# A cross-attention pipeline of two layers: later transposed scores, maxima split in PSUM, queries three units ahead, all phases written out

## The edit

All phases are written out one by one; the loops (`walk`, `Fori`) that ran 16 of the phases are gone. The phase lists of all engines are new:

- The transposed scores lie `LAG = 14` groups behind the scores instead of 12. In phase t, TensorE computes groups 2 to 7 of unit t-2 in steps 0 to 5, and groups 0 and 1 of unit t-1 in steps 6 and 7.
- `transpose_max` comes ahead of `project_qk`. The copy of the maxima into 96 columns (L529) is gone: 32 rows are split. The rest after the first part stays in PSUM (`rest_ps`) instead of SBUF (`max_rest`). The three rows go out in three DMAs, each as soon as its part is there.
- Queries are projected three units ahead (`AHEAD`), not two; SyncE loads a unit's stacks in the phase after its parts were stored.
- `transpose_attn` and `project_out` stand later in TensorE's list, behind steps 3 and 5, and the second half of `probs_v` closes the phase. VectorE normalises one half ahead of group 3's maximum and the other at the end, has residual and statistics between groups 6 and 7, and no longer applies them: that (`normed`) moves to GpSimd.
- Layer 0's output is written straight into `x_sb`, with no copy by DMA. Layer 1's values are put in their final place in layer 0 (`v_later`), so that layer 1's copy (L603) goes. The mask is not split any more.
- In the start-up, ScalarE issues five of the first loads, eight matmuls on zeros run at the beginning, the stack rows aren't cleared any more, and the large loads of rows and x come later. The mask's all-reduce comes behind unit 1's split in GpSimd's list.

```diff
-LOOPS = ((0, 4, 12), (1, 20, 28))
+LAG = 14
+AHEAD = 3
...
+            def load_max_rows(u):
+                slot, two = u % RING, u % 2
+                need(sp, scoresT_ready, KV * (u - RING + 1))
+                for part, step in enumerate((1, 3, 4)):
+                    sp.wait_ge(maxT_step, MAXT_STEPS * u + step)
+                    sp.dma_start(q_stack[TERM_ROWS + part:TERM_ROWS + part + 1, slot],
+                                 max_parts[:, two, part]).then_inc(max_rows_loaded[two], 16)
...
+            for t in range(-AHEAD, UNITS + 5):
                 if live(t - 1):
+                    load_max_rows(t - 1)
+                if BATCH <= t - 4 < UNITS:
+                    store_y(t - 4)
+                if live(t + 2):
+                    load_stacks(t + 2)
+                if live(t + AHEAD):
+                    store_parts(t + AHEAD)
+                b = t + 5
+                if 2 <= b < BATCH:
+                    need(sp, v_projected, b - RING + 1)
+                    load_inputs(sp, b)
...
+                nc.gpsimd.tensor_scalar(normed[:], z[:], mean_var[:, 0:1], rstd[:, 0:1],
+                                        ALU.subtract, ALU.mult).then_inc(ln_step, 1)
...
+                if 0 < t + AHEAD < UNITS:
+                    split_qk(pool, t + AHEAD)
+                if t == -2:
+                    flags()
...
+                nc.vector.tensor_copy(parts[:, 0], maxT_ps).then_inc(maxT_step, 1)
+                dve.wait_ge(maxT_step, done + 1)
+                nc.vector.tensor_tensor(rest_ps, maxT_ps, parts[:, 0], ALU.subtract).then_inc(maxT_step, 1)
+                dve.wait_ge(maxT_step, done + 2)
+                nc.vector.tensor_copy(parts[:, 1], rest_ps).then_inc(maxT_step, 1)
+                dve.wait_ge(maxT_step, done + 3)
+                nc.vector.tensor_tensor(parts[:, 2], rest_ps, parts[:, 1], ALU.subtract).then_inc(maxT_step, 1)
...
+            def transpose_attn(u):
+                pe.wait_ge(o_normed, 2 * (u + 1))
...
+            def phase(t, masked):
+                g = KV * t - LAG
```

More of the change, by code:

```diff
@@ L106, in sem, with sems @@
             return ctx.enter_context(nc.semaphore(name))
+        def sems(name, count):
+            return [sem(f"{name}{n}") for n in range(count)]
         q_scratch = nc.dram_tensor("q_scratch", (UNITS, PARTS, P, KT * L), BF16).ap()
@@ new lines, in add_bo @@
+            def add_bo(u):
+                layer, b = place(u)
+                if u == 0:
+                    pool.wait_ge(rows_loaded, 16)
+                if layer == 0 and b % X_GROUP == 0:
+                    pool.wait_ge(x_loaded[b // X_GROUP], 16)
+                if layer == 1:
+                    pool.wait_ge(ln_step, LN_STEPS * (b + 1))
+                need(pool, norm_step, NORM_STEPS * (u - 1) + 1)
+                nc.gpsimd.tensor_tensor(x_bo[:], x_sb[:, b], rows_sb[:, layer, 0:D], ALU.add).then_inc(x_bo_ready, 1)
@@ L742, in probs_v, with project_v @@
-            def probs_v(u, ru, half):
-                need(pe, exp_done, KV * u + HALF * (half + 1))
+            def project_v(b, t):
+                if live(t - 1):
+                    pe.wait_ge(maxT_step, MAXT_STEPS * t)
+                else:
+                    need(pe, v_ready, 2 * b)
+                for k in range(KT):
+                    mm = nc.tensor.matmul(v_ps, ctx_sb[:, b % RING, k], wkv_sb[:, k, 1],
+                                          start=(k == 0), stop=(k == KT - 1))
+                mm.then_inc(v_projected, 1)
@@ new lines, in transpose_max, with probs_v @@
+            def transpose_max(u):
+                pe.wait_ge(max_done, KV * (u + 1))
+                if live(u - 3):
+                    pe.wait_ge(norm_step, NORM_STEPS * (u - 3) + 1)
+                else:
+                    pe.wait_ge(v_ready, 2 * (u + 2))
+                nc.tensor.transpose(maxT_ps, row_max[:, u % 2], identf[:]).then_inc(maxT_ready, 1)
+            def probs_v(u, half):
+                layer, b = place(u)
+                pe.wait_ge(exp_done, KV * u + HALF * (half + 1))
@@ L827, in phase @@
-                if live(t - 4) and place(t - 4, loop_layer)[0] == 0:
-                    transpose_y(t - 4, r, loop_layer)
-                if now:
-                    scores(t, r, 4, masked)
-                if before:
-                    scoresT(t - 1, r1, 0, masked)
-                if ahead and layer_ahead == 0:
-                    project_v(t + 2, ra)
-                if now:
-                    scores(t, r, 5, masked)
-                if before:
-                    scoresT(t - 1, r1, 1, masked)
@@ L839, in phase @@
-                if last:
-                    probs_v(t - 2, r2, 1)
-                if now:
-                    scores(t, r, 6, masked)
-                if before:
-                    scoresT(t - 1, r1, 2, masked)
-                if now:
-                    scores(t, r, 7, masked)
-                if before:
-                    scoresT(t - 1, r1, 3, masked)
-                if last:
-                    transpose_o(t - 2, 1)
-            pe.wait_ge(ident_step, 6)
-            for t in range(FIRST_PHASE, 0):
-                phase(0, t, None, False)
+                scores(t, 4, masked)
@@ L856, in _ @@
+                scores(t, 7, masked)
+                scoresT(g + 7, masked)
+                if live(t - 2):
+                    probs_v(t - 2, 1)
+            pe.wait_ge(awake_set, 1)
+            for n in range(8):
+                nc.tensor.matmul(s_bank[n % 2][:], awake[:, 0:P], awake[:], start=True, stop=True)
+            pe.wait_ge(ident_step, 2)
+            for t in range(-AHEAD, 0):
+                phase(t, False)
             pe.wait_ge(flag_ready, 1)
@@ L858, in _ @@
             with pe.If(any_mask):
-                walk(pe, lambda turn, step, layer: phase(turn, step, layer, True), 0)
+                for t in range(UNITS + 4):
+                    phase(t, True)
             with pe.Else():
-                walk(pe, lambda turn, step, layer: phase(turn, step, layer, False), 0)
+                for t in range(UNITS + 4):
+                    phase(t, False)
 def kernel(**inputs):
```

817 lines of the change are left out of this document (337 added, 480 removed).

## The program it belongs to

```python
# x, context: (16, 128, 256); 32 query heads, 8 key/value heads, head size 8
q = hidden @ Wq + bq ; k = context @ Wk + bk ; v = context @ Wv + bv
scores = einsum('bkgld,bksd->bkgls', q, k) / sqrt(8) + mask
attn   = softmax(scores, axis=-1)
out    = einsum('bkgls,bksd->bkgld', attn, v)
out    = out.reshape(b, l, 256) @ Wo + bo
x      = out + hidden
return (x - mean(x)) * rsqrt(var(x) + 1e-6) * gamma + beta
```

## Baseline

| what | us |
|---|---|
| runs of the kernel | 409.84, 413.18, 413.09; median 413.09 |
| span of the profiled execution | 413.5 |
| TensorE busy in it | 332.6 |
| VectorE busy | 303.6 |
| GpSimd busy | 249.6 |
| ScalarE busy | 237.1 |

### Its profile

One profiled execution on the slowest core, in us unless ns is written; L12 is line 12 of the kernel. 1 busy time (PEld: TensorE's weight loads), 2 busy tenths in 40 slices (PEclk: granted clock), 3 DMA queues, 4 the chain that ended last, 5 costly groups with the idle time before them and its releaser, 6 DMA issues.

```text
span 413.5 us, 10069 instructions
## 1 busy us (share of the span) xinstructions
PE 332.6 (80%) x2688; PEld 220.3 (53%) x2688; DVE 303.6 (73%) x796; ACT 237.1 (57%) x530; POOL 249.6 (60%) x505
## 2 busy tenths in 40 slices
PE   3371478898799798979989888988888988888982
PEld 3361355665566564756646555555555655544431
DVE  4432347787669586867969899989989999997832
ACT  2210146677467475756757777766656766654760
POOL 8046505676568576666757766666666766664234
PEclk9855569999889898998989999999999999998997
DMA  7715744544635445453434333333333333331000
GB/s 203 196 35 148 177 112 131 141 131 122 154 88 152 130 131 143 124 151 95 123 108 119 106 109 105 97 116 104 100 113 106 105 110 107 105 93 35 15 29 25
DMA packets 45928, 46.44 MB, mean 112 GB/s; under 512 B 12736, under 2 KB 40640, under 8 KB 43584
## 3 DMA queue, kind: packets, MB, share of 16 engines
q1 hardware_dynamic: 45888, 45.96, 39.8%
HBM read 33.10 MB, written 9.96 MB: 104 GB/s over the span
## 4 chain that ended last, share of the span: by engine, by line
PE 35%; DMA 28%; DVE 18%; issue 11%; POOL 3%; SPq 2%; DVEq 1%; POOLq 0%
DMA q_stack<-max_parts 24%; PE oT_bank L748 9%; PE t_bank L680 8%; PE s_bank L665 8%; DVE row_max L523 5%; PE qk_bank L722 3%; DVE max_parts L546 3%; DVE max_parts L544 3%; PE o_bank L761 2%; DMA mask_sb<-mask 2%; DVE max_rest L541 2%; DMA q_scratch<-q_parts 2%; PE misc_bank L700 2%; DVE max_parts L539 2%; DVE v_ones L603 1%
## 5 line engine op out<-in xcount | busy, mean ns | idle before, releaser
L523 DVE TENSOR_REDUCE row_max<-s_bank 128x4 f32<-128x512 f32 x256 | 171.5, 681 | 68.7 <-PE s_bank L665 67.5
L436 ACT ACTIVATE probs<-t_bank 128x512 f32<-128x512 f32 x256 | 148.7, 602 | 86.7 <-PE t_bank L680 86.5
L680 PE MATMUL t_bank<-q_stack,k_stack 99*128 99x512 bf16 x256 | 102.2, 400 | 44.0 <-DMA q_stack<-max_parts 43.9
L665 PEld LDWEIGHTS s_bank<-k_stack,q_stack 96*128 96x128 bf16 x1024 | 77.4, 103 | 92.2 <-issue 44.5
L665 PE MATMUL s_bank<-k_stack,q_stack 96*128 96x128 bf16 x1024 | 106.2, 230 | 19.7 <-DMA k_stack<-k_scratch 16.5
L748 PE MATMUL oT_bank<-probs,v_ones 128*32 128x512 f32 x512 | 72.7, 642 | 0.2 <-ACT probs L436 0.2
L393 POOL TENSOR_TENSOR scaled<-normed,rows_sb 128x256 f32<-128x256 f32 x32 | 23.2, 726 | 52.8 <-DVE normed L584 52.8
L680 PEld LDWEIGHTS t_bank<-q_stack,k_stack 99*128 99x128 bf16 x256 | 25.7, 101 | 52.2 <-DMA q_stack<-max_parts 44.2
L452 ACT ACTIVATE qT<-qk_bank,bq_scaled 128x128 f32<-128x128 f32 x64 | 23.4, 366 | 49.4 <-PE qk_bank L727 29.3
L441 ACT ACTIVATE oT_sb<-oT_bank 128x512 f32<-128x512 f32 x64 | 39.1, 610 | 18.7 <-PE oT_bank L748 18.7
L236 POOL TENSOR_TENSOR q_rest<-qT,q_parts 128x256 f32<-128x256 f32 x31 | 20.9, 675 | 42.9 <-ACT q_parts L452 33.5
(11 more groups left out here) (67 smaller groups left out, 432.6 us busy)
## 6 DMA issues: line engine op xcount, KB each, us to landing
q_stack<-q_scratch SPq DMA_DIRECT2D x32, 576.0 KB
q_scratch<-q_parts SPq DMA_DIRECT2D x32, 192.0 KB, 2.5
k_stack<-k_scratch SPq DMA_DIRECT2D x32, 144.0 KB
xT_sb<-xT SPq DMA_DIRECT2D x16, 128.0 KB, 2.8
ctx_sb<-ctxT SPq DMA_DIRECT2D x16, 128.0 KB, 3.4
x_sb<-x SPq DMA_DIRECT2D x16, 128.0 KB, 2.5
x_sb<-y SPq DMA_DIRECT2D x16, 128.0 KB, 2.5
result<-y SPq DMA_DIRECT2D x16, 128.0 KB, 2.3
```

Of the source, the lines that this page charges most:

```text
L436: nc.scalar.activation(probs[:, ru % 2, kv], t_bank[kv % 2][:], ACT.Exp).then_inc(exp_done, 1)
L523: nc.vector.tensor_reduce(row_max[:, ru % 2, GROUP * kv:GROUP * (kv + 1)], s_bank[kv % 2][:].rearrange("p (g s) -> p g s", g=GROUP), AX.X, ...
L665: mm = nc.tensor.matmul(s_bank[kv % 2][:, g * S:(g + 1) * S], q_stack[0:SCORE_ROWS, ru, GROUP * kv + g], k_stack[0:SCORE_ROWS, ru, kv], st ...
L680: mm = nc.tensor.matmul(t_bank[kv % 2][:], k_stack[0:STACK_ROWS, ru, kv], q_stack[0:STACK_ROWS, ru, GROUP * kv:GROUP * (kv + 1)], start=Tr ...
```

## Expected

The maxima's DMA was the largest link before (24%); afterwards a closed VectorE-TensorE cycle through `transpose_attn` would set the phase. Start-up 52 + layer 0 160 + layer 1 154 + drain 24 = 390 us, range 369 to 404.

## On the chip

The edit saved 5.4% of the run time.

| | us | ratio to the kernel before | 95% interval |
|---|---|---|---|
| before, 4 runs | 413.13 | | |
| after, 4 runs | 389.29 (388.00 to 390.51) | 0.9455 | 0.9394 to 0.9515 |
| after once more, beside other runs of before (410.13) | 389.94 | 0.955 | 0.9451 to 0.9649 |

The medians are over all runs, while the ratios and intervals leave out runs that were more than 1.5% above the fastest of their kernel, so the two need not agree. The forecast was 390 us. The profiled execution of the kernel after has a span of 388.7 us. Its page begins so: busy times, the chain that ended last by engine, and two groups that the prediction spoke of.

What follows compares the result with a forecast made beforehand.

Steps and rivals of the forecast that it cites:

- The wait for the maxima's DMA goes with the lag: Transposed scores, needing maxima in step 6 instead of 4: layer 1's wait of 0.98 us gone, 2 us left in layer 0.
- The new cycle through `transpose_attn`: VectorE's row through `transpose_attn` to group 6's scores: closed cycle of 10.2 us, taken as 10.25 a phase in layer 1.
- 2 us of waits left in layer 0 and 10.5 a phase: Layer 0: 15 phases of 10.5 us plus 2 us of DMA waits in total, 160 us.
- `transpose_y`: Layer 0: lies in the cycle as a pair of transposes like the 0.31 us one, giving 10.5 a phase.
- projecting k and v: TensorE in layer 0: fills the idle time instead of adding to it.
- Start-up of 52: Start to unit 1's transposed maxima: 52 us instead of 60.4, bounds 44 to 60, with the all-reduce at 21.
- the order itself: Start-up, GpSimd: unit 1 split before the all-reduce, near 12 to 14 us, so its stack is ready after unit 0's groups.
- `normed` on GpSimd at 0.73: GpSimd takes over `normed` from VectorE: 0.73 us, between 0.40 and hardly over 1.45; nothing waits for it in the phases.
- the drain: End of the run, behind the last maxima: 24 us instead of 23.3.
- TensorE as the bound (369): Rival: VectorE's row is shorter than summed, phases of 9.3 and 10.2 us, 369 us in all; chance 0.20.
- Late landings (402): Rival: SyncE's queue late in layer 0, rows landing 0.7 us late on the mean, 402 us; chance 0.17.
- The three DMAs one behind the other: Rival: the maxima's three DMAs run in sequence, making the kernel slower, 436 us at phases of 12.0; chance 0.07.

Runs made afterwards that it cites:

- after_again: The changed kernel run again unchanged, beside other runs of the kernel before: 389.94 us, ratio 0.955.
- lag12: Against the changed kernel, only the lag of the transposed scores went back from 14 to 12 groups: 409.15 us, ratio 0.9884.
- dve_in: Changed kernel plus one unused VectorE statistics operation per phase, inside the row, between the maxima's split and group 1's maximum: 398.86 us, ratio 0.9757.
- dve_out: Changed kernel plus the same unused VectorE statistics operation, outside the row, ahead of group 5's maximum: 390.17 us, ratio 0.9553.
- flags_first: Changed kernel with the mask's all-reduce back ahead of unit 1's split in GpSimd's list: 385.06 us, ratio 0.9375.
- late_stats: Changed kernel with half of `probs_v` ahead of `transpose_attn`, the all-reduce off GpSimd, and statistics a phase later behind group 4's maximum: 368.50 us, ratio 0.9047.
- the first fix: Changed kernel with `transpose_attn` a step later, behind the first half of `probs_v`: 384.62 us, ratio 0.9412, where 375 to 379 us was expected.

## Review

### Why the prediction was right, and where its terms were not

- *The wait for the maxima's DMA goes with the lag: right.* No such wait is left in the layers of after's profile (one of 0.28 us in that of after_again), and lag12 shows that this is most of the gain. What the prediction mis-sized is its cost before: it saw 0.98 us in a phase and 2.92 at the longest, and took the clock of 0.94 in layer 0 only as a fact. The clock was part of the price: TensorE was busy 154.5 us in layer 0 before and 150.3 after, at 0.99, for nearly the same matmuls. Nor was the wait a steady one: five of the 15 phases took 13.2 to 15.5 us, each with such a wait of 2.0 to 2.9 and slow matmuls behind it, and the other ten 9.0 to 11.6. The longest, in the trace of before:

```profile
104.16 0.27 PE L739 MATMUL misc_bank<-identf,row_max 128*96 128x128 f32 x1
...
111.49 0.61 PE L680 MATMUL t_bank<-q_stack,k_stack 99*128 99x512 bf16 x1 [2.66 <-DMA q_stack<-max_parts]
...
113.74 1.94 PE L748 MATMUL oT_bank<-probs,v_ones 128*32 128x512 f32 x8
...
119.66 0.27 PE L739 MATMUL misc_bank<-identf,row_max 128*96 128x128 f32 x1
```

- *The new cycle through `transpose_attn`: right, and the term that decided.* Place, members and order were as summed; dve_in and dve_out show that its length sets the phase. It measured 9.88 instead of 10.2: `project_out` 0.87 to the next scores, not 1.05; the split 1.14, not 1.25; and I had rounded up to 10.25. The split was short for another reason than I gave: the slow operations of the earlier trace rows were those beside GpSimd's tensor_tensor, as shown above. Over 15 phases, with the first and last ones, 5.3 us.
- *2 us of waits left in layer 0 and 10.5 a phase: too much.* None of the waits came, and the cycle was shorter as in layer 1. `transpose_y` cost 0.27 in it (10.14 against 9.88), as I had taken. But projecting k and v, which I let fill idle time only, added 0.2 to the phases that have it. Together 5.4 us too much.
- *Start-up of 52: the step that failed.* The all-reduce was put at 21 and came at 25.96: unit 1's split begins at 14.67 and lasts 3.3, and the switch took 7.99, not 7. TensorE's first scores were put 1 us behind the all-reduce and came 5.2 behind it, at 31.14, which the trace of before could have warned of, though not settled: there they came 5.9 behind it (16.85 to 22.7), and the profile names a wait for `k_stack`. Unit 2's split was put at 30 and ran at 34.86. Together 6.5 us. And the order itself, counted as a gain, cost: flags_first shows 5 to 7.5 us in the start-up. The Trainium skill (GPSIMD Engine Reference, on instruction dispatch) has about 6 us for the first call of freshly loaded code. Taken for each switch the trace does not agree, with 7.99 in the kernel after on the way to the all-reduce, and 9.17, 8.52 and 7.21 on the way back in before, after and flags_first.
- *`normed` on GpSimd at 0.73: mis-sized.* It takes 1.22, within the bounds. Nothing waits for it in the phases, as said. In the drain it does count, with `x_bo` behind it in GpSimd's list, for which `z` of the last unit waits 2.32 us; that could be most of the 2.9 by which the drain missed; it was not tried.
- *The rivals.* TensorE as the bound (369) did not come, for the reason given there, but its terms were right: with the cycle cut, late_stats has 9.35 and 10.04 a phase against 9.3 and 10.2. Late landings (402) came in numbers only with the shorter lag, in lag12; at lag 14 no kernel has more than two in its layers, the longest 0.51 us. The three DMAs one behind the other: no sign of it at lag 14, in either way of sending them. From issue to landing they take 2.4 us in the median, where I had 3.1 for one, by the view of the tile `max_parts` in the kernel after:

```profile
DMA to landing us min/median/max: 1.8/2.4/4.7
```

The forecast hit within 1 us because two errors of +6.5 and +2.9 met two of -5.4 and -5.3; that is luck. The cases and their chances held up better than the terms.

### What to carry to other kernels

Where engines run fixed lists, look for the closed cycle: start at an instruction that waits, follow its releaser up its own list to the instruction there that waited, and go on until you are back; its length is the phase, whatever the busy shares say, and it gets shorter by cutting one engine's row, not by unloading the engine. After each cut ask for the next cycle at once: here the first fix gave less than half of what it promised, as the same row was met a step later. And allow for slower matmuls behind a wait of TensorE: two of lag12's phases paid 3 us for them, others nothing.
